# Expert layers of a hybrid block: rows fetched in column pieces and turned on VectorE

## The chip, the cores and the metric

One NeuronCore of one Trainium2 chip runs the whole program. The metric is the device time of one execution in microseconds; the kernel before was run three times. The engines named here: TensorE (PE; its weight loads are PEld), VectorE (DVE), ScalarE (ACT), GpSimd (POOL) and SyncE (SP), which only issues DMAs and waits.

## The reference, cut to what matters

```python
x = x + linear_attention(layernorm(x))      # 8 batches x 512 tokens x 128
x = x + ffn(layernorm(x))                   # expert layer one
x = x + fast_weight_memory(layernorm(x))    # delta rule over 256-step scan, 16 heads
x = x + ffn(layernorm(x))                   # expert layer two

def ffn(h):                                 # E = 8 experts, F = 512
    g = softmax(h @ Wr)
    w, idx = top_k(g, 2)
    w = w / sum(w)
    out = relu(h @ W1[e]) @ W2[e]           # for each expert e
    return sum over the two chosen of w * out
```

Everything is float32.

## The kernel before

Four stages follow each other: linear attention, expert layer one, the delta memory (`delta_memory`, four groups `g` of tokens, with a triangular solve on VectorE for each), and expert layer two. x stays in SBUF throughout.

In an expert layer every token is sent twice, once for each chosen expert, as a row of 130 floats (128 of data, the weight, the number of its place in the output) by indirect DMA into `expert_rows` in HBM, sorted by expert. The rows are then worked on in 71 blocks of 128. For block j:

- `fetch` (L1255, SP): reads from a table in SBUF where the block starts, waits that the slot is free, and issues one DMA that brings 128 rows of 130 floats into `blk` (20 slots). Tokens lie on the partitions.
- `turn` (L1284, TensorE): transposes the 128 data columns into a PSUM bank (L1289); `turned` (L1316, ScalarE) copies that to `blkT` in SBUF (L1319).
- `take` (L1327, VectorE, in layer two every other one ScalarE): copies the expert's W1 to `w1_now`.
- `hidden` (L1291, TensorE): four products of 128x128 with W1 (L1298); `relu` on ScalarE (L1324).
- `output` (L1302, TensorE): four products with the expert's W2, picked by a dynamic slice (L1309); `weigh` on ScalarE scales by the row's weight (L1339).
- `scatter` (GpSimd, L1271): an indirect DMA writes the rows to their places in `expert_parts`.

The order of each engine is written out by hand. TensorE runs `turn` three blocks and `hidden` two blocks ahead of `output`. VectorE does the routing of the last tokens between the blocks, GpSimd sends their rows (L276) paced by how many `hidden` are done (`begun`), and SP waits at blocks 40 (layer one) and 24 and 40 (layer two) for the next part of the block table and for those sends. From block 31 or 32 on SP also stores eight tails of filler rows (L325). SP, TensorE and VectorE each read the table for themselves.

In the delta memory `keys_and_queries(g)` computes 32 tiles on TensorE, turned into features by ScalarE and VectorE (L2194), with pair products between them. On VectorE the steps of `solve(m, i)` run partly between these tiles (BESIDE), partly before them (the calls in the main list), with normalizations whose roots GpSimd computes.

Of the kernel before, what the change touches and what calls it, by code (L numbers as in the profile page):

```python
# [11 lines left out]
P = 128  # L12
# [647 lines left out]
def linear_attention(K, C, A, inp, normd, rows, parts):  # L660
# [3 lines left out]
    with ExitStack() as ctx:  # L664
# [78 lines left out]
        block_table = BlockTable(K, C, "f", rows, rn_flat[:, ExpertLayer.BLOCK_SLOTS * ROW:][:, 0:1280], ((0, A_FULL), (A_FULL, BLOCKS)))  # L743
        ffn = ExpertLayer(K, C, ctx, "f", 0, rows, parts, homes, wide_bank[0:2], ring, wide_bank[2:4])
        later = phiqT[1][:, :, :].rearrange("p a n -> p (a n)")
# [54 lines left out]
        def _(pe):  # L800
# [145 lines left out]
            over_batches(body)  # L946
            ffn.turn(pe, 0)
            ffn.turn(pe, 1)
            ffn.weights_loaded(pe)
            pe.wait_ge(y_added, LAST)  # L950
            ffn.hidden(pe, 0)
            ffn.turn(pe, 2)
            ffn.hidden(pe, 1)
            for j in range(BLOCKS):
                if j + 3 < BLOCKS:
                    ffn.turn(pe, j + 3)
                if j + 2 < BLOCKS:
                    ffn.hidden(pe, j + 2)
                ffn.output(pe, j)
                if j in (3, 5, 8):  # L960
                    route_slot(LAST - 1)
                    (router.turn, router.score, router.rank)[(3, 5, 8).index(j)](pe, LAST - 1)
                elif j in (11, 13, 16):
                    route_slot(LAST)
                    (router.turn, router.score, router.rank)[(11, 13, 16).index(j)](pe, LAST)

        @block.scalar
        def _(act):
# [39 lines left out]
            over_batches(body)  # L1008
            ffn.turned(act, 0)
            ffn.turned(act, 1)  # L1010
            ffn.relu(act, 0)
            ffn.turned(act, 2)
            ffn.relu(act, 1)
            for j in range(BLOCKS):
                if j + 3 < BLOCKS:
                    ffn.turned(act, j + 3)
                if j + 2 < BLOCKS:
                    ffn.relu(act, j + 2)
                ffn.weigh(act, j)
                if j == 3:  # L1020
                    router.turned(act, LAST - 1)
                elif j == 7:
                    router.exponent(act, LAST - 1)
                elif j == 11:
                    router.turned(act, LAST)
                elif j == 15:
                    router.exponent(act, LAST)
# [64 lines left out]
        def _(dve):  # L1092
# [92 lines left out]
            for j in range(W1_AHEAD):  # L1185
                ffn.take(dve.tensor_copy, dve, j)
            add_output(LAST - 1)
            route_slot(LAST - 1)
            router.statistics(dve, LAST - 1)
            for j in range(BLOCKS):  # L1190
                if j + W1_AHEAD < BLOCKS:
                    ffn.take(dve.tensor_copy, dve, j + W1_AHEAD)
# [25 lines left out]
class ExpertLayer:  # L1218


    BLOCK_SLOTS = SLOTS
    FLOATS = {"blkT": HID_SLOTS * P, "hidT": HID_SLOTS * FC * P, "w1_now": W1_SLOTS * FF}

    def __init__(self, K, C, ctx, tag, n_use, rows, parts, homes, t_bank, hid_bank, y_bank):
        self.K, self.C, self.rows, self.parts = K, C, rows, parts
# [5 lines left out]
        self.w1_now = homes["w1_now"].rearrange("p (u c) -> p u c", u=W1_SLOTS)  # L1231
        self.t_bank, self.hid_bank, self.y_bank = t_bank, hid_bank, y_bank
        self.F = C["ffn_sems"]
# [21 lines left out]
    def fetch(self, sp, j):  # L1255
        b, u = self.slot(j)
        row = sp.value_load(self.C["table"][0:1, 0, j:j + 1], min_val=0, max_val=UNUSED)
        if j >= SLOTS:
            sp.wait_ge(self.F["y_stored"][u // 2], self.of_pair(u // 2, j // SLOTS))
        sp.dma_start(self.blk[u], self.rows[bass.ds(row, P), :]).then_inc(self.F["blk_in"][u // 2], 16)  # L1260

# [21 lines left out]

    def turn(self, pe, j):  # L1284
        b, u = self.slot(j)
        pe.wait_ge(self.F["blk_in"][u // 2], self.of_pair(u // 2, j // SLOTS + 1))
        if b >= 2:
            pe.wait_ge(self.F["blkT_ready"], b - 1)
        pe.transpose(self.t_bank[j % 2][:, 0:P], self.blk[u][:, 0:DIM], self.C["ident"][:, :]).then_inc(self.F["blkT_done"], 1)  # L1289

# [23 lines left out]


    def turned(self, act, j):  # L1316
        b = self.first + j
        act.wait_ge(self.F["blkT_done"], b + 1)
        act.copy(self.blkT[:, b % HID_SLOTS, :], self.t_bank[j % 2][:, 0:P]).then_inc(self.F["blkT_ready"], 1)  # L1319

# [70 lines left out]
def delta_memory(K, C, cd, gd, inp, rows, parts, out):  # L1391
# [6 lines left out]
    with ExitStack() as ctx:  # L1398
# [76 lines left out]
        router = Router(K, C, ctx, "g_route", r_bank, None, None, rows, late_sents)  # L1475
        ffn = ExpertLayer(K, C, ctx, "g", 1, rows, parts, homes, (s_bank, g_bank[0]), ring[0:2], ring[2:4])
        block_table = BlockTable(K, C, "g", rows, exps[:, :, :].rearrange("p a n -> p (a n)"),
# [21 lines left out]

        LATE_VALUES = 14  # L1500

# [92 lines left out]
        def _(pool):  # L1594
# [94 lines left out]
            j = NT  # L1689
            for r, b, between in ((5, 10, 3), (6, 18, 0), (7, 26, 0)):  # L1690
                for k in range(between):
# [12 lines left out]
            for j in range(j, BLOCKS):  # L1704
                ffn.begun(pool, 34 + (j - 19) * 37 // 52)
                ffn.scatter(pool, j)

        @block.tensor
        def _(pe):
# [13 lines left out]

            def late_values(m):

                for k in range(LATE_VALUES, 16):
                    pe.wait_ge(S["kq_ready"], 32 * (m + 1) + 29 + k - LATE_VALUES)
                    project_value(m, k)

            def values(m):  # L1730
                if m == 0:
                    pe.wait_ge(S["kq_ready"], 32)
                else:
                    pe.wait_ge(S["outT_ready"], 16 * m)
                for k in range(LATE_VALUES if m + 1 < NG else 16):
                    if k == 8 and m + 1 < NG:
# [23 lines left out]
            def keys_and_queries(g):  # L1760
# [43 lines left out]
                for p in range(PAIRS):  # L1804
                    if p + 1 < PAIRS:
                        project(p + 1)
                    elif g > 0:
                        late_values(g - 1)
                    products(p)
# [53 lines left out]
            for m in range(NG):  # L1863
# [3 lines left out]
                mix_values(m)  # L1867
            pe.wait_ge(S["sums_read"], NG)
            ffn.turn(pe, 0)
            ffn.weights_loaded(pe)  # L1870
            ffn.hidden(pe, 0)
            pe.wait_ge(S["att_read"], NG)
            ffn.turn(pe, 1)
            ffn.turn(pe, 2)
            ffn.hidden(pe, 1)
            for j in range(BLOCKS):
                if j + 3 < BLOCKS:
                    ffn.turn(pe, j + 3)
                if j + 2 < BLOCKS:
# [7 lines left out]
        def _(act):  # L1887
# [10 lines left out]
            def values(m):  # L1898
                if m == 0:
                    act.wait_ge(S["own_step"], 2)  # L1900
                    act.wait_ge(S["parts_added"], 6)
                for k in range(LATE_VALUES if m + 1 < NG else 16):
                    if k == 8 and m + 1 < NG:
# [14 lines left out]
            def keys_and_queries(g):  # L1918
# [13 lines left out]
                for n in range(32):  # L1932
# [4 lines left out]
                    if n % 4 == 3 and n >= 4:  # L1937
                        gram_copy(n // 4 - 1)
                for k in range(LATE_VALUES if g > 0 else 16, 16):
                    copy_value(g - 1, k)  # L1940
                gram_copy(PAIRS - 1)
# [50 lines left out]
            for j in range(W1_AHEAD):  # L1992
                take(j)
            ffn.turned(act, 0)
            ffn.turned(act, 1)
            ffn.relu(act, 0)
            ffn.turned(act, 2)
            ffn.relu(act, 1)
            for j in range(BLOCKS):
                if j + 3 < BLOCKS:  # L2000
                    ffn.turned(act, j + 3)
                if j + 2 < BLOCKS:
# [12 lines left out]
        def _(dve):  # L2015
# [98 lines left out]
            def build(m, q):  # L2114
# [3 lines left out]
                if n >= 2:  # L2118
# [7 lines left out]
            SOLVE_PARTS = 8 + T  # L2126
            BEFORE = {1: 1, 2: 11, 3: 7}
            BESIDE = {1: (3, 5, 7, 9, 10, 11, 12, 13, 14, 15, 16, 17, 18, 19, 20), 2: (1, 4, 6, 8, 10),
                      3: (1, 3, 4, 6, 8, 9, 10, 12, 13)}

# [149 lines left out]

            for i in range(7):
                solve(1, i)
            residual(0)
            normalize(2)
            statistics(3)
            output_statistics(0)
            output_normalize(0)
            for i in range(7, BEFORE[2]):
                solve(1, i)
            keys_and_queries(2)  # L2290
# [3 lines left out]
            place(0)  # L2294
            solve(2, 1)
            solve(2, 2)
            choose(1)
# [3 lines left out]
            place(1)  # L2301
            for i in range(3, 6):
                solve(2, i)
            output_normalize(1)
            for i in range(6, BEFORE[3]):
                solve(2, i)
            keys_and_queries(3)
# [23 lines left out]
            for j in range(W1_AHEAD):  # L2331
                take(j)
            place(4)
            residual(3)
            route_statistics(5)
            output_statistics(3)
            for j in range(BLOCKS):
                if j + W1_AHEAD < BLOCKS:
                    take(j + W1_AHEAD)
# [37 lines left out]
def build(nc, a):  # L2377
# [9 lines left out]
    with ExitStack() as ctx:  # L2387
# [35 lines left out]
        }  # L2423
        C["ffn_sems"] = {name: K.sem(f"e_{name}") for name in ("blkT_done", "blkT_ready", "w1_ready", "w1_copied", "hid_done", "hid_ready", "y_done",
                                                               "y_ready")}
# [36 lines left out]
```

## Time and profile before

| | us |
|---|---|
| median of 3 runs | 1005.59 (1002.29 to 1007.55) |
| the profiled execution | 1003.51 |
| its span | 1001.8 |
| PE busy | 923.7 (92%) |
| DVE busy | 542.0 (54%) |
| ACT busy | 543.0 (54%) |
| POOL busy | 369.1 (37%) |
| mean granted TensorE clock | 0.980 |

The page's busy times are sums over four stages that have different limits; expert layer one lies at about 296 to 443 us of the span, layer two at 819 to 980. An engine's timeline shows each instruction's start and length; for SP, whose work isn't counted as busy, the listing of a line's instructions gives their durations.

### The profile page before, as it was taken

What the parts mean: (1) busy time and instruction counts of PE and PEld (TensorE: products, weight loads), DVE (VectorE), ACT (ScalarE), POOL (GpSimd) and SP (SyncE); (2) the same over time, 40 slices, a digit from 0 to 9 for tenths busy, and PEclk for the clock granted to TensorE, in tenths of its full rate; (3) what the DMA queues carried; (4) which work ended last, traced back from release to release, by engine and by line L of the source; (5) the groups of instructions that cost most, each with busy time, mean ns of one, the idle gap of its engine ahead of it and who ended that gap; (6) DMA issues with size and microseconds to landing.
All of it is one profiled execution on the core that took longest, in us unless ns stands there. A gap on an engine that the chain in (4) does not pass through costs nothing.

```text
span 1001.8 us, 31573 instructions
## 1 busy us (share of the span) xinstructions
PE 923.7 (92%) x11919; PEld 689.3 (69%) x11919; DVE 542.0 (54%) x1912; ACT 543.0 (54%) x1082; POOL 369.1 (37%) x387
## 2 busy tenths in 40 slices
PE   6999999999999999969998998999899999988990
PEld 6446655665689999965543674576458699988990
DVE  4236455354576532217579558775986787740104
ACT  2543343424305555536666666785578576666760
POOL 1300312331234776642140202123332447776760
PEclk9999999999999999989999999999999999999995
DMA  8844314413413233223020220120016413233317
GB/s 215 227 87 86 73 44 99 107 31 84 102 31 86 80 92 94 59 81 103 3 85 3 66 66 1 46 90 18 15 57 202 121 40 82 63 95 86 95 39 252
DMA packets 83508, 82.77 MB, mean 83 GB/s; under 512 B 12335, under 2 KB 64388, under 8 KB 82848
## 3 DMA queue, kind: packets, MB, share of 16 engines
q1 hardware_dynamic: 68864, 58.30, 22.4%
q0 software_dynamic: 10176, 19.04, 6.1%
q10 hardware_dynamic: 4320, 3.41, 1.2%
q8 instruction: 99, 1.62, 0.7%
q14 instruction: 49, 0.40, 0.1%
HBM read 53.96 MB, written 27.64 MB: 81 GB/s over the span
## 4 chain that ended last, share of the span: by engine, by line
PE 74%; DVE 11%; issue 5%; ACT 4%; DMA 3%; POOL 2%; SPq 1%; DVEq 0%; POOLq 0%; ACTq 0%
PE b_ring L1776 7%; PE a_ring L1298 6%; PE a_wide L1309 6%; PE a_ring L820 6%; PE a_ring L824 6%; PE a_wide L838 5%; PE b_ring L1298 5%; PE a_y L879 4%; PE b_ring L1309 4%; PE b_g L1825 4%; PE b_g L1798 4%; PE b_ring L1720 3%; PE b_ring L1840 2%; DVE b_kq L2194 2%; ACT early L1952 2%
## 5 line engine op out<-in xcount | busy, mean ns | idle before, releaser
L1776 PE MATMUL b_ring<-b_hT,b_qkT 128*128 128x512 f32 x256 | 122.4, 615 | 9.6 <-DVE b_kq L2194 8.8
L2194 DVE SCALAR_TENSOR_TENSOR b_kq<-b_exp,b_ring 128x512 f32<-128x512 f32 x128 | 83.0, 683 | 35.6 <-ACT b_exp L1936 33.9
L276 POOL DMA_INDIRECT expert_rows<-f_route_sent,f_route_place_id x64 | 62.7, 979 | 97.6 <-DVE f_route_place_id L232 50.9
L1936 ACT ACTIVATE b_exp<-b_ring 128x512 f32<-128x512 f32 x128 | 73.7, 602 | 36.9 <-PE b_ring L1776 21.8
L1776 PEld LDWEIGHTS b_ring<-b_hT,b_qkT 128*128 128x128 f32 x256 | 45.9, 192 | 66.9 <-issue 40.9
L977 ACT ACTIVATE phik<-a_ring 128x512 f32<-128x512 f32 x64 | 38.2, 597 | 81.4 <-PE a_ring L820 81.4
L276 POOL DMA_INDIRECT expert_rows<-g_route_sent,g_route_place_id x48 | 52.6, 1096 | 75.6 <-PE b_ring L1840 28.5
L1298 PE MATMUL b_ring<-b_v,b_kq 128*128 128x128 f32 x568 | 75.2, 275 | 0.6 <-issue 0.4
L1298 PE MATMUL a_ring<-phik 128*128 128x128 f32 x568 | 75.1, 275 | 0.5 <-ACT phik L1319 0.5
L1309 PE MATMUL b_ring<-wide,b_v 128*128 x568 | 75.0, 276 | 0.0
L1309 PE MATMUL a_wide<-wide,phiqT 128*128 x568 | 74.7, 275 | 0.0
L1271 POOL DMA_INDIRECT expert_parts<-phiqT,a_rn_wide x59 | 59.6, 1010 | 39.4 <-ACT phiqT L1339 14.8
L1298 PEld LDWEIGHTS b_ring<-b_v,b_kq 128*128 128x128 f32 x568 | 69.2, 192 | 1.1 <-issue 0.6
L1298 PEld LDWEIGHTS a_ring<-phik 128*128 128x128 f32 x568 | 69.1, 192 | 0.7 <-issue 0.7
L1309 PEld LDWEIGHTS b_ring<-wide,b_v 128*128 128x128 f32 x568 | 69.0, 192 | 0.2
L1309 PEld LDWEIGHTS a_wide<-wide,phiqT 128*128 128x128 f32 x568 | 69.0, 192 | 0.0
L1825 PE MATMUL b_g<-b_oT,b_outT 128*128 128x128 f32 x512 | 64.8, 281 | 4.1 <-ACT b_outT L1964 3.9
L1333 DVE COPY phik<-wide 128x512 f32 x71 | 30.0, 427 | 67.6 <-PE a_ring L1298 59.7
L1271 POOL DMA_INDIRECT expert_parts<-b_v,b_hT x56 | 55.5, 990 | 27.5 <-issue 13.5
L1825 PEld LDWEIGHTS b_g<-b_oT,b_outT 128*128 128x128 f32 x512 | 59.3, 192 | 6.4 <-ACT b_outT L1964 4.6
L820 PE MATMUL a_ring<-feat_k,a_xnT 128*128 128x512 f32 x128 | 60.8, 610 | 0.8 <-ACT a_xnT L971 0.8
L824 PE MATMUL a_ring<-a_xnT,feat_q 128*128 128x512 f32 x128 | 61.2, 616 | 0.0
(332 smaller groups left out, 1813.1 us busy)
## 6 DMA issues: line engine op xcount, KB each, us to landing
a_rn_wide<-norm_compact SPq DMA_DIRECT2D x28, 512.0 KB, 8.4
wide<-in_L_ffn_W SPq DMA_DIRECT2D x32, 256.0 KB, 5.6
a_rn_wide<-expert_rows SPq DMA_DIRECT2D x71, 65.0 KB, 2.0
b_coef<-gram_compact SPq DMA_DIRECT2D x4, 1024.0 KB, 4.8
early<-expert_parts SPq DMA_DIRECT2D x16, 256.0 KB, 5.1
b_hT<-expert_rows SPq DMA_DIRECT2D x56, 65.0 KB
x<-in_L_attn_a_x SPq DMA_DIRECT2D x8, 256.0 KB, 4.6
early<-expert_parts SPq DMA_DIRECT2D x4, 512.0 KB, 5.8
```

The source lines that it names most:

```text
L276: pool.indirect_dma_start(self.rows, bass.IndirectOffsetOnAxis(self.place_id[:, k, n:n + 1], 0), self.sent[:, n, k, :], None).then_inc(sel ...
L820: ins = pe.matmul(bank[:, :], xnT[par][:, n * P:(n + 1) * P], A["feat_k"][:, half * 512:half * 512 + 512], start=True, stop=True)
L824: ins = pe.matmul(bank[:, :], A["feat_q"][:, p * P:(p + 1) * P], xnT[par][:, :], start=True, stop=True)
L838: ins = pe.matmul(wide_bank[half][:, :], xn[par][:, n, :], phik[:, n, half * 512:half * 512 + 512], start=(n == 0), stop=(n == NT - 1))
L879: ins = pe.matmul(y_of(t)[:, n * P:(n + 1) * P], phiqT[par][:, p, n * P:(n + 1) * P], kv[par][:, p, 0:DIM], start=(p == 0), stop=(p == PAI ...
L1271: pool.indirect_dma_start(self.parts, bass.IndirectOffsetOnAxis(self.blk[u][:, DIM + 1:ROW].bitcast(U32), 0), self.y[u], None, bounds_chec ...
L1298: ins = pe.matmul(self.hid_bank[j % 2][:, f * P:(f + 1) * P], self.w1_now[:, b % W1_SLOTS, f * P:(f + 1) * P], self.blkT[:, b % HID_SLOTS, ...
L1309: ins = pe.matmul(self.y_bank[j % 2][:, 0:P], self.hidT[:, b % HID_SLOTS, f, :], self.C["w2"][:, bass.ds(e, 1), f, :].rearrange("p a c -> ...
L1776: pe.matmul(ring[n % 4][:, :], w, hT[:, g % 2, half * 512:half * 512 + 512], start=True, stop=True)\
L1825: ins = pe.matmul(g_bank[t // 4][:, (t % 4) * P:(t % 4 + 1) * P], outT[:, p % 2, t, :, :], C["b_oT"][:, p, :], start=(p == 0 and t % 4 == ...
L1936: act.activation(exps[:, n % EXPS, :], ring[n % 4][:, :], ACT.Exp, bias=-1.0).then_inc(S["exp_ready"], 1)
L2194: dve.scalar_tensor_tensor(out=kq[:, p % 2, half:half + FOURS // 2, slot:slot + T * FOUR], in0=exps[:, n % EXPS, :].rearrange("p (a n) -> ...
```

## The change

Fetching: a block's row DMA becomes five, all on SP. Four bring 32 columns each, from all 128 rows, so arranged that 32-row groups stand beside each other: piece a lands on partitions 32a to 32a + 31 as four runs of 32 floats, with row v of each group on partition v. The fifth brings the last two columns as before. VectorE's transpose, which turns 32x32 blocks in place of each other, then yields the whole 128x128 transpose, from SBUF to SBUF. TensorE's `turn`, its PSUM banks and ScalarE's `turned` go. VectorE runs three turns ahead; each waits for five times the former count of DMAs, and for `hidden` four blocks back.

Order: in the delta memory two value projections of group 0 move to the end of `keys_and_queries(0)`; some solving steps of groups 1 and 2 move ahead of or between normalizations, and group 2 has two more before `keys_and_queries(3)`. GpSimd's scatters in layer two are paced by other blocks.

```diff
@@ ExpertLayer
+    SIDE = 32
+    FETCHES = P // SIDE + 1
+    TURN_AHEAD = 3
 def fetch(self, sp, j):
-        sp.dma_start(self.blk[u], self.rows[bass.ds(row, P), :]).then_inc(self.F["blk_in"][u // 2], 16)
+        S = self.SIDE
+        for a in range(P // S):
+            sp.dma_start(self.blk[u][a * S:(a + 1) * S, 0:DIM].rearrange("v (b c) -> v b c", c=S),
+                         self.rows[bass.ds(row, P), a * S:(a + 1) * S].rearrange("(b v) c -> v b c", v=S))\
+                .then_inc(self.F["blk_in"][u // 2], 16)
+        sp.dma_start(self.blk[u][:, DIM:ROW], self.rows[bass.ds(row, P), DIM:ROW]).then_inc(self.F["blk_in"][u // 2], 16)
-    def turn(self, pe, j):
+    def turn(self, dve, j):
         b, u = self.slot(j)
-        pe.wait_ge(self.F["blk_in"][u // 2], self.of_pair(u // 2, j // SLOTS + 1))
-        if b >= 2:
-            pe.wait_ge(self.F["blkT_ready"], b - 1)
-        pe.transpose(self.t_bank[j % 2][:, 0:P], self.blk[u][:, 0:DIM], self.C["ident"][:, :]).then_inc(self.F["blkT_done"], 1)
+        dve.wait_ge(self.F["blk_in"][u // 2], self.FETCHES * self.of_pair(u // 2, j // SLOTS + 1))
+        if b >= HID_SLOTS:
+            dve.wait_ge(self.F["hid_done"], b - HID_SLOTS + 1)
+        dve.transpose(self.blkT[:, b % HID_SLOTS, :], self.blk[u][:, 0:DIM]).then_inc(self.F["blkT_ready"], 1)
-    def turned(self, act, j):
-        b = self.first + j
-        act.wait_ge(self.F["blkT_done"], b + 1)
-        act.copy(self.blkT[:, b % HID_SLOTS, :], self.t_bank[j % 2][:, 0:P]).then_inc(self.F["blkT_ready"], 1)
@@ vector, both layers, in the loop over the blocks
             for j in range(BLOCKS):
+                if j + ffn.TURN_AHEAD < BLOCKS:
+                    ffn.turn(dve, j + ffn.TURN_AHEAD)
                 if j + W1_AHEAD < BLOCKS:
@@ gpsimd, layer two
-            for r, b, between in ((5, 10, 3), (6, 18, 0), (7, 26, 0)):
+            for r, b, between in ((5, 10, 3), (6, 20, 3), (7, 28, 0)):
-                ffn.begun(pool, 34 + (j - 19) * 37 // 52)
+                ffn.begun(pool, 36 + (j - 22) * 5 // 7)
@@ delta memory
-        LATE_VALUES = 14
+        LATE_VALUES, FIRST_VALUES = 14, 2
+        def values_beside(g):
+            return (0, 0, FIRST_VALUES) if g == 0 else (g - 1, LATE_VALUES, 16)
+        def values_between(m):
+            return FIRST_VALUES if m == 0 else 0, LATE_VALUES if m + 1 < NG else 16
-            BEFORE = {1: 1, 2: 11, 3: 7}
+            BEFORE = {1: 1, 2: 11, 3: 9}
-                      3: (1, 3, 4, 6, 8, 9, 10, 12, 13)}
+                      3: (1, 3, 4, 6, 8, 9, 10)}
@@ vector, delta memory: groups 1 and 2
-            for i in range(7):
+            for i in range(9):
                 solve(1, i)
             residual(0)
             normalize(2)
             statistics(3)
             output_statistics(0)
+            for i in range(9, BEFORE[2]):
+                solve(1, i)
             output_normalize(0)
-            for i in range(7, BEFORE[2]):
-                solve(1, i)
...
-            solve(2, 1)
-            solve(2, 2)
+            for i in range(1, 7):
+                solve(2, i)
```

## Rows read from the trace of the kernel before

**Rows 1.** The page's part 1: busy us, share of span, instructions.
```profile
PE 923.7 (92%) x11919; PEld 689.3 (69%) x11919; DVE 542.0 (54%) x1912; ACT 543.0 (54%) x1082; POOL 369.1 (37%) x387
```

**Rows 2.** Stretches of both layers: length, busy us (x instructions), clock, DMA share, GB/s.
```profile
299.60:438.00 138.40, 137.91 (x1236) 137.51 (x1236) 48.73 (x181) 80.70 (x216) 87.45 (x86) 1.00 0.28 77
826.00:977.00 151.00, 142.41 (x1260) 140.57 (x1258) 56.71 (x252) 99.27 (x252) 106.55 (x106) 1.00 0.28 76
```

**Rows 3.** Timeline, layer one, one block: start us, us, instruction, [idle before].
```profile
340.20 0.14 PEld L1289 LDWEIGHTS a_wide<-ident,a_rn_wide 128*128 128x128 f32 x1
...
340.32 0.97 PEld L1298 LDWEIGHTS a_ring<-phik 128*128 128x128 f32 x8
340.42 1.06 PE L1298 MATMUL a_ring<-phik 128*128 128x128 f32 x8
...
341.52 0.60 ACT L1324 ACTIVATE phiqT<-a_ring 128x512 f32<-128x512 f32 x1 [0.48 <-PE a_ring L1298]
...
342.10 0.14 PEld L1289 LDWEIGHTS a_wide<-ident,a_rn_wide 128*128 128x128 f32 x1
```

**Rows 4.** Waits of 299 to 440 us: who, for whom, us, times, longest.
```profile
PEld a_wide L1289 <- DMA a_rn_wide<-expert_rows: 0.2, 1, 0.2
```

**Rows 5.** Timeline of SP's queue, first fetches of layer one and layer two.
```profile
296.48 32.52 SPq L1260 DMA_DIRECT2D a_rn_wide<-expert_rows  x30
...
819.01 15.78 SPq L1260 DMA_DIRECT2D b_hT<-expert_rows  x15
```

**Rows 6.** Instructions of L1257 and L1260: ns min/median/max, first and last start.
```profile
L1257 SPq TENSOR_LOAD <-table x142: 262/270/474, 295.5 to 949.4; - x142
L1257 SPq FUSED_REGOPS  x142: 152/152/179, 296.0 to 949.7; - x142
...
L1260 SPq FUSED_REGOPS  x142: 37/37/48, 296.3 to 951.8; - x142
L1260 SPq MOVE a_rn_wide<-expert_rows x71: 29/29/38, 296.4 to 410.7; - x71
L1260 SPq DMA_DIRECT2D a_rn_wide<-expert_rows x71: 332/333/382, 296.5 to 410.8; - x71
```

**Rows 7.** Instructions of L1309, the same columns.
```profile
L1309 PEldq FUSED_REGOPS  x568: 46/46/60, 303.5 to 974.7; - x190
```

**Rows 8.** Issues of SP's other DMAs (L1561, L418, L1546, L1554, L1525), the same columns.
```profile
L1561 SPq DMA_DIRECT2D early<-expert_parts x4: 360/818/1542, 454.6 to 456.8; - x4
...
L418 SPq DMA_DIRECT2D wide<-in_L_ffn_W x16: 433/444/1655, 29.2 to 775.8; - x16
...
L1546 SPq DMA_DIRECT2D mix_compact<-b_mix x16: 569/614/1043, 551.9 to 788.8; - x16
...
L1554 SPq DMA_DIRECT2D b_mix_tok<-mix_compact x8: 624/636/1614, 556.6 to 792.3; - x8
...
L1525 SPq DMA_DIRECT2D gram_compact<-wide x32: 637/637/830, 505.2 to 760.7; - x32
```

**Rows 9.** The page's part 6: a layer-one fetch, KB each, median us to landing.
```profile
a_rn_wide<-expert_rows SPq DMA_DIRECT2D x71, 65.0 KB, 2.0
```

**Rows 10.** The chain that ended last, ends of both layers: start us, us, what.
```profile
438.91 0.38 ACT phiqT L1339
439.59 0.98 POOL expert_parts L1271
...
440.88 2.09 DMA expert_parts<-phiqT,a_rn_wide
...
977.49 2.09 DMA expert_parts<-b_v,b_hT
```

**Rows 11.** VectorE's instructions by line: busy us, mean ns, idle before.
```profile
L2222 DVE STREAM_TRANSPOSE b_sums<-b_prod 128x288 f32<-128x288 f32 x4 | 1.9, 479 | 0.1
```

**Rows 12.** DMA queues in 300 to 400 us: packets, MB, share of 16 engines.
```profile
q1 hardware_dynamic: 9840, 4.55, 19.7%
```

**Rows 13.** TensorE's waits in 443 to 822 us, the columns of rows 4.
```profile
PE b_ring L1776 <- DVE b_kq L2194: 8.8, 10, 2.6
```

More of the change, by code:

```diff
@@ L743, in linear_attention @@
         block_table = BlockTable(K, C, "f", rows, rn_flat[:, ExpertLayer.BLOCK_SLOTS * ROW:][:, 0:1280], ((0, A_FULL), (A_FULL, BLOCKS)))
-        ffn = ExpertLayer(K, C, ctx, "f", 0, rows, parts, homes, wide_bank[0:2], ring, wide_bank[2:4])
+        ffn = ExpertLayer(K, C, ctx, "f", 0, rows, parts, homes, ring, wide_bank[2:4])
         later = phiqT[1][:, :, :].rearrange("p a n -> p (a n)")
@@ L946, in _ @@
             over_batches(body)
-            ffn.turn(pe, 0)
-            ffn.turn(pe, 1)
             ffn.weights_loaded(pe)
@@ L951, in _ @@
             ffn.hidden(pe, 0)
-            ffn.turn(pe, 2)
             ffn.hidden(pe, 1)
             for j in range(BLOCKS):
-                if j + 3 < BLOCKS:
-                    ffn.turn(pe, j + 3)
                 if j + 2 < BLOCKS:
@@ L1008, in _ @@
             over_batches(body)
-            ffn.turned(act, 0)
-            ffn.turned(act, 1)
             ffn.relu(act, 0)
-            ffn.turned(act, 2)
             ffn.relu(act, 1)
             for j in range(BLOCKS):
-                if j + 3 < BLOCKS:
-                    ffn.turned(act, j + 3)
                 if j + 2 < BLOCKS:
@@ L1186, in _ @@
                 ffn.take(dve.tensor_copy, dve, j)
+            ffn.turn(dve, 0)
             add_output(LAST - 1)
+            for j in range(1, ffn.TURN_AHEAD):
+                ffn.turn(dve, j)
             route_slot(LAST - 1)
@@ L1221, with __init__ @@
     BLOCK_SLOTS = SLOTS
+    SIDE = 32
+    FETCHES = P // SIDE + 1
+    TURN_AHEAD = 3
     FLOATS = {"blkT": HID_SLOTS * P, "hidT": HID_SLOTS * FC * P, "w1_now": W1_SLOTS * FF}
-    def __init__(self, K, C, ctx, tag, n_use, rows, parts, homes, t_bank, hid_bank, y_bank):
+    def __init__(self, K, C, ctx, tag, n_use, rows, parts, homes, hid_bank, y_bank):
         self.K, self.C, self.rows, self.parts = K, C, rows, parts
@@ L1231, in __init__ @@
         self.w1_now = homes["w1_now"].rearrange("p (u c) -> p u c", u=W1_SLOTS)
-        self.t_bank, self.hid_bank, self.y_bank = t_bank, hid_bank, y_bank
+        self.hid_bank, self.y_bank = hid_bank, y_bank
         self.F = C["ffn_sems"]
@@ L1475, in delta_memory @@
         router = Router(K, C, ctx, "g_route", r_bank, None, None, rows, late_sents)
-        ffn = ExpertLayer(K, C, ctx, "g", 1, rows, parts, homes, (s_bank, g_bank[0]), ring[0:2], ring[2:4])
+        ffn = ExpertLayer(K, C, ctx, "g", 1, rows, parts, homes, ring[0:2], ring[2:4])
         block_table = BlockTable(K, C, "g", rows, exps[:, :, :].rearrange("p a n -> p (a n)"),
@@ L1722, in project_value, with spare_values @@
                     .then_inc(S["v_full"], 1)
-            def late_values(m):
-                for k in range(LATE_VALUES, 16):
-                    pe.wait_ge(S["kq_ready"], 32 * (m + 1) + 29 + k - LATE_VALUES)
+            def spare_values(g):
+                m, first, end = values_beside(g)
+                for k in range(first, end):
+                    pe.wait_ge(S["kq_ready"], 32 * g + 29 + k - first)
                     project_value(m, k)
@@ L1734, in values @@
                     pe.wait_ge(S["outT_ready"], 16 * m)
-                for k in range(LATE_VALUES if m + 1 < NG else 16):
+                for k in range(*values_between(m)):
                     if k == 8 and m + 1 < NG:
@@ L1806, in keys_and_queries @@
                         project(p + 1)
-                    elif g > 0:
-                        late_values(g - 1)
+                    else:
+                        spare_values(g)
                     products(p)
@@ L1867, in _ @@
                 mix_values(m)
-            pe.wait_ge(S["sums_read"], NG)
-            ffn.turn(pe, 0)
             ffn.weights_loaded(pe)
             ffn.hidden(pe, 0)
-            pe.wait_ge(S["att_read"], NG)
-            ffn.turn(pe, 1)
-            ffn.turn(pe, 2)
             ffn.hidden(pe, 1)
             for j in range(BLOCKS):
-                if j + 3 < BLOCKS:
-                    ffn.turn(pe, j + 3)
                 if j + 2 < BLOCKS:
@@ L1898, in values @@
             def values(m):
[L1899 to L1902, printed above, removed]
+                for k in range(*values_between(m)):
                     if k == 8 and m + 1 < NG:
@@ L1938, in keys_and_queries @@
                         gram_copy(n // 4 - 1)
-                for k in range(LATE_VALUES if g > 0 else 16, 16):
-                    copy_value(g - 1, k)
+                if g == 0:
+                    act.wait_ge(S["own_step"], 2)
+                    act.wait_ge(S["parts_added"], 6)
+                m, first, end = values_beside(g)
+                for k in range(first, end):
+                    copy_value(m, k)
                 gram_copy(PAIRS - 1)
@@ L1993, in _ @@
                 take(j)
-            ffn.turned(act, 0)
-            ffn.turned(act, 1)
             ffn.relu(act, 0)
-            ffn.turned(act, 2)
             ffn.relu(act, 1)
             for j in range(BLOCKS):
-                if j + 3 < BLOCKS:
-                    ffn.turned(act, j + 3)
                 if j + 2 < BLOCKS:
@@ L2301, in _ @@
             place(1)
-            for i in range(3, 6):
+            for i in range(7, BEFORE[3]):
                 solve(2, i)
             output_normalize(1)
-            for i in range(6, BEFORE[3]):
-                solve(2, i)
             keys_and_queries(3)
@@ L2333, in _ @@
             place(4)
+            for j in range(ffn.TURN_AHEAD):
+                ffn.turn(dve, j)
             residual(3)
@@ L2337, in _ @@
             for j in range(BLOCKS):
+                if j + ffn.TURN_AHEAD < BLOCKS:
+                    ffn.turn(dve, j + ffn.TURN_AHEAD)
                 if j + W1_AHEAD < BLOCKS:
@@ L2423, in build @@
         }
-        C["ffn_sems"] = {name: K.sem(f"e_{name}") for name in ("blkT_done", "blkT_ready", "w1_ready", "w1_copied", "hid_done", "hid_ready", "y_done",
+        C["ffn_sems"] = {name: K.sem(f"e_{name}") for name in ("blkT_ready", "w1_ready", "w1_copied", "hid_done", "hid_ready", "y_done",
                                                                "y_ready")}
```

## The prediction

> **What bounds the kernel now.** I read the page's busy line first: TensorE is busy 92% of 1001.8 us [rows 1]. That is an average, so I went next to the two expert layers, the only stages that the first half of the change touches. In layer one TensorE is busy 137.9 of 138.4 us at a granted clock of 1.00 (the 2.4 GHz level), in layer two 142.4 of 151.0, while VectorE, ScalarE and GpSimd are between a third and 70% busy [rows 2]. The timeline of one block gives the period [rows 3]: TensorE's loads run from one transpose (340.20) to the next (342.10), 1.90 us. Between 340.20 and 340.32 lies the transpose, so it owns 0.12 us of TensorE's queue although its own row lasts longer, since matmuls are pipelined. The other 1.78 us are `hidden` and `output`. In the waits TensorE's transposes lost 0.2 us to a fetch in all of layer one [rows 4]. Fetching is hidden now, and the next question is by how much. The answer is in SP's queue, which is easily overlooked because DMA issues are not counted as busy: in layer one 30 fetches went out in 32.52 us, in layer two 15 in 15.78 us [rows 5], so a fetch costs SP (32.52 - 0.33) / 29 = 1.11 us, against a block's 1.90. SP has a reserve of 0.79 us per block, no more.
>
> **SP's queue, the part that decides.** What the 1.11 us hold [rows 6]: table load 0.270, bounds 0.152, an assertion, one register operation for the address 0.037, a MOVE 0.029, the issue 0.333, and some 0.045 between instructions (1.11 less 0.84 for the six, by six). The head, up to the address, is then 0.58, and one DMA with an address of its own 0.037 + 0.029 + 3 x 0.045 + issue = 0.20 + issue, here 0.53. The change issues five DMAs where one was: four pieces and the rest of two columns. Is the address worked out again for each? `output` slices one dynamic expert four ways, and its line has 568 register operations for 142 blocks, one a slice [rows 7], so I take yes; the floor is no, 0.333 + 0.045 = 0.38 for each further DMA.
>
> The issue of a piece is not in the trace: 32 partitions, in each four runs of 128 B. Nearest rows [rows 8]: with several runs and all 128 partitions, 0.360 (at its least, L1561) and 0.444 (L418); with several runs on fewer partitions 0.614 (32, L1546), 0.636 (64, L1554), 0.637 (8, L1525). No issue of SP's in these rows is under 0.3 us. The piece is nearest to the last three, and I take 0.60; the ends are 0.333, as the plain fetch, and 0.637.
>
> Per fetch, c: forecast 0.58 + 4 x 0.80 + 0.53 = **4.31 us**. With pieces at 0.444: 0.58 + 4 x 0.64 + 0.53 = 3.67; at 0.360: 3.35; all five at 0.333: 3.23; no second address as well: 1.11 + 4 x 0.38 = 2.63. Pieces at 0.637: 4.46. All of these are above 1.90, so SP becomes the bound in both layers whichever row is right. Twenty slots ahead don't help: fetching starts at 296.48, and the first transpose waits for fetch 0, so there is no stock to live on.
>
> **When the layers then end.** SP starts a little before its first issue (0.74) and does 71 fetches and eight tails (the same instructions, 1.11 each); behind the last issue (which begins 0.38 before SP is done) come landing 2.0 [rows 9], turn about 0.25, `hidden` and `output` 1.06 each, ReLU 0.60 [rows 3], weigh 0.38, scatter 0.98, its landing 2.09 [rows 10], with seven handovers of about 0.2: 10 us. Layer one: 296.48 - 0.74 + 71c + 8.9 - 0.38 + 10 = 314.3 + 71c, now 440.88 + 2.09 = 442.97 [rows 10]. Layer two: 819.01 in place of 296.48 gives 836.8 + 71c, now 977.49 + 2.09 = 979.58. Together 142c - 271.5, so **+340 us** at 4.31.
>
> **What TensorE and ScalarE are spared.** 142 transposes at 0.12 are 17 us at most, and 142 copies of ScalarE. That is the whole prize if fetching stays hidden; under an SP-bound stage it is nothing, as TensorE's 1.78 us fit inside 4.31, even at the lower clock level, where they would be 3.56.
>
> **VectorE's turn.** The transpose of 128x288 took 0.479 [rows 11], so 128 columns are about 0.213 at that rate, 0.25 with a start: 18 us a layer beside 49 to 57 busy of 138 to 151 [rows 2]. Hidden. But the turn waits for a landing, and behind it on VectorE stand the W1 copies, routing and the block table; for these wait TensorE, GpSimd's sends, and SP itself at its table waits. The tightest is layer two's fetch 40, behind sends that wait for `hidden` of block 35: SP needs 5c = 22 us and eight tails' share in between, the chain about 7 for landing, turn, `hidden` and send plus the send's landing. Free, and the later GpSimd scatters (behind block 36 where fetch 42 needs them) too.
>
> **The DMA engines.** In 300 to 400 us SP's queue moved 9840 packets in 19.7% of 16 engines, 32 ns each [rows 12]. A fetch becomes 640 data packets and 80 for its semaphores: 720 x 32 / 16 = 1.44 us of each engine a block, an upper bound for shorter packets. Under c. The Trainium skill ("DMA: Bandwidth & Descriptors", Specifications) names 512 B as the least for line rate, with a read-modify-write below it; that rule speaks against pieces of 128 B. If each data packet cost double here, the same sum would be 2.7 us, which only the lowest c would feel.
>
> **The solving order.** Two value projections of group 0 go beside its last pair, and solving steps fill VectorE's waits for roots. TensorE lost 8.8 us to keys and queries in that stage, in ten pieces [rows 13]. I take -3 us, with -6 to +3 as bounds.
>
> **Sum.** The profiled execution took 1003.51 (span 1001.8 and 1.7 around it), 2.1 under the median of the three runs. 1003.5 + 340 - 3 = **1340 us**.
>
> **Rivals.**
> 1. SP-bound, but with cheap pieces: the run of 128 B costs as on 128 partitions. c is 3.23 to 3.67: 142c - 271.5 is +187 to +250, so 1187 to 1250. For it: the plain fetch and L1561. Against it: every multi-run row with fewer partitions. Chance 0.32.
> 2. One address serves the five DMAs, with cheap pieces: c 2.63 to 3.0, 1099 to 1152. Against it: rows 7. Chance 0.05.
> 3. Pressure: the generator or the queue holds a later issue up, as in L1561, whose four issues have a median of 0.818 and a worst of 1.542 [rows 8]. By the code each of those moves 8 x 128 rows of 512 B, a piece 128 runs of 128 B. With pieces at 0.75, c is 4.9 and the time 1425. Chance 0.07.
> 4. The other side: further issues cost SP nearly nothing, and TensorE stays the bound. It decides below c = 1.78, thus at (1.78 - 1.11) / 4 = 0.17 us a DMA, half of the cheapest issue in the rows. Then the layers give back 17 us and the order 3: 984. The Trainium skill ("DMA: Bandwidth & Descriptors", Issuing engines are not separate DMA queues) calls the sequencer's time to initiate a DMA "usually small relative to the DMA itself", which is this case; 0.333 against a landing of 2.0 agrees with the words, but issues add up in one queue where landings overlap. Chance 0.04. That the gain and a partial SP bound cancel to within 0.5%: 0.01.
>
> **Chances and range.** Forecast 0.51. The measurement tells about 0.5% from no change. Faster 0.04, same 0.01, slower 0.95. From rival 1's lower end, 1185, to 1375, which covers pieces at 0.637 (1362) and the order's bounds: it leaves out rivals 2 to 4, 0.17.
>
> **What would show it.** In SP's queue, L1260's DMAs back to back with some 4.3 us from one table load to the next; the piece's issue near 0.60 (rival 1: 0.33 to 0.44); one register operation and one MOVE for each DMA. TensorE about 40% busy in the layers, waiting for VectorE's `blkT`, VectorE's turn waiting for `expert_rows`. Layer one ends near 620. If the turns' waits are short and TensorE's period is 1.78, rival 4 is right and the sum has failed at the price of an issue.

## The result, and the profile after

The changed kernel takes **1201.83 us** (median of 10 runs, 1198.0 to 1207.57) where the one before takes 1007.05 (10 runs beside them): a ratio of 1.195, 95% interval 1.192 to 1.198. The profiled execution took 1199.1, its span 1197.4. That lies in the range of the prediction, but not at its forecast of 1340.

The first view is the page: busy shares, and the chain of work that ended last, by engine and line.

```profile
PE 982.1 (82%) x11777; PEld 734.7 (61%) x11777; DVE 576.5 (48%) x2054; ACT 519.9 (43%) x940; POOL 363.2 (30%) x387
...
PE 42%; SPq 32%; issue 12%; DVE 6%; DMA 4%; ACT 2%; POOL 2%; POOLq 0%; DVEq 0%; ACTq 0%
SPq L1260 19%; PE b_ring L1784 7%; SPq L1255 5%; SPq L1263 5%; PE a_ring L820 5%; PE a_ring L824 5%; PE a_wide L838 5%; PE a_y L879 4%; PE b_ring L1727 4%; PE b_g L1806 3%; PE b_g L1833 2%; DVE b_kq L2191 2%; PE b_ring L1848 1%; PE a_wide L849 1%; PE a_wide L858 1%
```

SP's queue, which had 1% of that chain, now has 32%, nearly all of it on the fetch's lines: the pieces (L1260), the table load (L1255) and the rest (L1263). The stretches of both layers, in the columns of [rows 2] (length, busy time of TensorE, its weight loads, VectorE, ScalarE and GpSimd, clock, DMA share, GB/s):

```profile
299.60:548.00 248.40, 167.50 (x1170) 159.58 (x1169) 69.78 (x255) 69.66 (x146) 88.20 (x89) 0.88 0.24 44
921.00:1176.00 255.00, 178.93 (x1365) 170.97 (x1365) 78.95 (x355) 92.17 (x188) 107.39 (x107) 0.87 0.25 47
```

TensorE, busy 137.9 of 138.4 us before, is busy two thirds of the time, at a lower granted clock, and no other engine has filled up. The waits of layer one (TensorE's, then VectorE's) say for whom:

```profile
PE a_ring L1302 <- DVE phik L1293: 69.9, 34, 4.0
...
DVE phik L1293 <- DMA a_rn_wide<-expert_rows: 144.3, 36, 7.0
```

TensorE waits for VectorE's turn, and the turn waits for rows to land; in [rows 4] that wait was 0.2 us. While it fetches, SP itself waits for nobody. Before, it ran ahead at times, and its fetches then waited for a slot until a scatter had landed:

```profile
SPq L1260 <- DMA expert_parts<-b_v,b_hT: 13.8, 12, 5.9
...
SPq L1260 <- DMA expert_parts<-b_v,b_kq: 8.7, 5, 3.4
...
SPq L1260 <- DMA expert_parts<-phiqT,a_rn_wide: 8.5, 5, 3.2
```

After, the same list of waits has none of a fetch for a slot, in either layer. So nothing behind the fetch, TensorE at its lower clock included, held SP up. SP's queue, in the timeline of layer one:

```profile
342.47 1.81 SPq L1260 DMA_DIRECT2D a_rn_wide<-expert_rows  x4
344.46 0.35 SPq L1263 DMA_DIRECT2D a_rn_wide<-expert_rows  x1
345.57 1.82 SPq L1260 DMA_DIRECT2D a_rn_wide<-expert_rows  x4
347.57 0.35 SPq L1263 DMA_DIRECT2D a_rn_wide<-expert_rows  x1
348.68 1.81 SPq L1260 DMA_DIRECT2D a_rn_wide<-expert_rows  x4
```

From one block's first piece to the next there are 3.10 us (342.47 to 345.57), where [rows 5] had 1.11; TensorE needs 1.78. What that time holds, as instructions of a line (ns min/median/max, first and last start):

```profile
L1260 SPq FUSED_REGOPS  x568: 37/37/48, 296.2 to 1163.4; - x190
...
L1260 SPq DMA_DIRECT2D a_rn_wide<-expert_rows x284: 316/317/1532, 296.4 to 536.7; - x142
...
L1263 SPq DMA_DIRECT2D a_rn_wide<-expert_rows x71: 351/352/1187, 298.4 to 537.2; - x71
```

The address is worked out for each of the pieces (568 register operations for 142 blocks), and a piece costs 0.317 us to issue. With its address, a piece takes 0.50 us of SP's queue: from the first of four to the rest there are 1.99 (342.47 to 344.46). The ends of the two layers, from the timeline (the next stage's first load) and the chain:

```profile
548.42 0.95 SPq L1350 DMA_DIRECT2D wide<-expert_parts  x2
```
```profile
1174.02 2.08 DMA expert_parts<-b_v,b_hT
```

Layer one hands over at 548.4 for 443.4 before, 105 us later. The first fetch of layer two is issued at 920.5 for 819.0, 101.5 later, so the stage between gave back 3.5; layer two's last rows land at 1176.1 for 979.6, another 95 us.

### The profile page after: what moved, and what is told of

Same layout as the page of the kernel before. It is cut to its first block, busy times and chain, and to the rows that moved or that the text cites. A ratio compares the mean times of both kernels' runs of the same rounds, so it can differ in the third digit from the quotient of the medians.

```text
span 1197.4 us, 32989 instructions
## 1 busy us (share of the span) xinstructions
PE 982.1 (82%) x11777; PEld 734.7 (61%) x11777; DVE 576.5 (48%) x2054; ACT 519.9 (43%) x940; POOL 363.2 (30%) x387
## 3 DMA queue, kind: packets, MB, share of 16 engines
q10 hardware_dynamic: 4320, 3.41, 1.0%
## 4 chain that ended last, share of the span: by engine, by line
PE 42%; SPq 32%; issue 12%; DVE 6%; DMA 4%; ACT 2%; POOL 2%; POOLq 0%; DVEq 0%; ACTq 0%
SPq L1260 19%; PE b_ring L1784 7%; SPq L1255 5%; SPq L1263 5%; PE a_ring L820 5%; PE a_ring L824 5%; PE a_wide L838 5%; PE a_y L879 4%; PE b_ring L1727 4%; PE b_g L1806 3%; PE b_g L1833 2%; DVE b_kq L2191 2%; PE b_ring L1848 1%; PE a_wide L849 1%; PE a_wide L858 1%
## 5 line engine op out<-in xcount | busy, mean ns | idle before, releaser
L1302 PE MATMUL a_ring<-phik 128*128 128x128 f32 x568 | 94.3, 319 | 74.3 <-DVE phik L1293 69.9
L1302 PE MATMUL b_ring<-b_v,b_kq 128*128 128x128 f32 x568 | 93.8, 317 | 72.1 <-DVE b_v L1293 71.5
L1302 PEld LDWEIGHTS a_ring<-phik 128*128 128x128 f32 x568 | 83.9, 227 | 81.0 <-DVE phik L1293 76.3
L1302 PEld LDWEIGHTS b_ring<-b_v,b_kq 128*128 128x128 f32 x568 | 82.8, 224 | 79.1 <-DVE b_v L1293 78.3
L1323 ACT ACTIVATE phiqT<-a_ring 128x512 f32<-128x512 f32 x71 | 42.4, 597 | 152.3 <-PE a_ring L1302 149.3
L1323 ACT ACTIVATE b_v<-b_ring 128x512 f32<-128x512 f32 x71 | 42.3, 596 | 116.2 <-PE b_ring L1302 114.1
L1293 DVE STREAM_TRANSPOSE phik<-a_rn_wide 128x128 f32<-128x128 f32 x71 | 21.9, 308 | 144.4 <-DMA a_rn_wide<-expert_rows 144.3
L1313 PE MATMUL b_ring<-wide,b_v 128*128 x568 | 88.9, 308 | 0.0
L1313 PEld LDWEIGHTS b_ring<-wide,b_v 128*128 128x128 f32 x568 | 82.7, 224 | 0.5 <-issue 0.2
L1293 DVE STREAM_TRANSPOSE b_v<-b_hT 128x128 f32<-128x128 f32 x56 | 17.1, 307 | 112.4 <-DMA b_hT<-expert_rows 96.8
```

The lines of the kernel that those rows point to most:

```text
L1302: ins = pe.matmul(self.hid_bank[j % 2][:, f * P:(f + 1) * P], self.w1_now[:, b % W1_SLOTS, f * P:(f + 1) * P], self.blkT[:, b % HID_SLOTS, ...
L1313: ins = pe.matmul(self.y_bank[j % 2][:, 0:P], self.hidT[:, b % HID_SLOTS, f, :], self.C["w2"][:, bass.ds(e, 1), f, :].rearrange("p a c -> ...
L1323: act.activation(self.hidT[:, b % HID_SLOTS, :, :], self.hid_bank[j % 2][:, :].rearrange("p (f n) -> p f n", f=FC), ACT.Relu).then_inc(sel ...
```

## The experiments

Theory: SP's own time to issue sets the layers, with the price of each DMA in SP's queue. Rivals: VectorE's turn with its waits; short packets on the DMA engines, or whatever else lies behind the issue.

**Order alone.** The delta memory's hunks of the diff on the kernel before. GpSimd's new pacing in layer two isn't among them; it stands in the runs that are made from the changed kernel, and wasn't tried by itself.

```diff
+            BEFORE = {1: 1, 2: 11, 3: 9}
+            for i in range(9):
                 solve(1, i)
             residual(0)
...
```

> Only the delta memory's order is changed; fetching and TensorE's turn stay as before. The stage between the expert layers (last store of layer one to first fetch of layer two) was 376.0 us before and 372.3 after. Theory 'the two halves are independent': about 3.7 us less than before, some 0.4%. Rival 'the stage only looked shorter because the layer before it ended differently': no change, within 1 us.

998.84 us beside 1007.26: ratio 0.992 (0.989 to 0.994), a gain of some 8 us. It needs nothing of the fetch's change, and it is larger than the 3.7 us expected from two traces. Where in the stage it arises isn't shown: this kernel's profiled execution was its longest, 1006.

**Five DMAs, TensorE's turn.**

```diff
-        sp.dma_start(self.blk[u], self.rows[bass.ds(row, P), :])...
+        for lo, hi in ((0, 32), (32, 64), (64, 96), (96, DIM), (DIM, ROW)):
+            sp.dma_start(self.blk[u][:, lo:hi], self.rows[bass.ds(row, P), lo:hi])...
...
```

> Before, with only the fetch split: five DMAs by columns (four of 32, one of 2) into the ordinary layout; TensorE still turns, VectorE has no turn. Theory 'SP's queue': a fetch costs 0.57 + 5 x about 0.50 to 0.53 = 3.1 to 3.2 us of SP, so the layers stretch as after the change and the time is 1195 to 1225. Rival 'VectorE's turn, its landing waits and what stands behind them': fetching stays hidden, about 1005. Rival 'short packets on the DMA engines': slow as well, about 1200, so this run speaks only on the first rival.

1222.06 us (ratio 1.213, 1.206 to 1.220). Nothing was moved to VectorE here, and the loss is there in full. It is 20 us more than after: 8 of them are the order, and 9 are four issues at 0.333 where a piece has 0.317, 142 times; the other 3 lie within the interval.

**One DMA, VectorE's turn (one_dve).**

```diff
-    FETCHES = P // SIDE + 1
+    FETCHES = 1
-        for a in range(P // S): ...
+        sp.dma_start(self.blk[u], self.rows[bass.ds(row, P), :])...
```

> After, with one plain DMA for a fetch; VectorE's turn stays, so the 32x32 blocks aren't moved to their places and the values differ. Theory 'SP's queue' and rival 'short packets': a fetch costs SP 1.11, TensorE is the bound again at about 1.78 a block: 1003.5 - 17 - 3.7 = 983, between 980 and 992. Rival 'VectorE's turn': stays far above 1005, towards 1200.

990.52 us (ratio 0.983, 0.977 to 0.989). VectorE's turn, with GpSimd's new pacing, is a gain, 8.3 us against order alone. This kernel leaves out the moving of the 32x32 blocks and so doesn't compute the layer; the same holds for two_packets, two_plain, three and halves below. Its fetches wait for slots again (18.4 us in all), as before the change. TensorE's weight loads in this kernel's timeline of layer one:

```profile
400.68 0.97 PEld L1297 LDWEIGHTS a_ring<-phik 128*128 128x128 f32 x8
401.57 0.97 PEld L1308 LDWEIGHTS a_wide<-wide,phiqT 128*128 128x128 f32 x8
402.46 0.97 PEld L1297 LDWEIGHTS a_ring<-phik 128*128 128x128 f32 x8
```

A block has 1.78 us (400.68 to 402.46), the 0.12 of [rows 3] is saved. That makes 17 us for 142 blocks; about half was given back, some of it to waits of TensorE for the turn:

```profile
PE a_ring L1297 <- DVE phik L1288: 2.8, 2, 1.6
```
```profile
PE b_ring L1297 <- DVE b_v L1288: 4.4, 4, 1.9
```

**Two DMAs, 640 short packets (two_packets).**

```diff
-        for a in range(P // S): ...
+        sp.dma_start(self.blk[u][:, 0:DIM].rearrange("p (b c) -> p b c", c=S),
+                     self.rows[bass.ds(row, P), 0:S].unsqueeze(1).to_broadcast([P, P // S, S]))...
         sp.dma_start(self.blk[u][:, DIM:ROW], self.rows[bass.ds(row, P), DIM:ROW])...
```

> After, with two DMAs for a fetch: one that fills all 128 partitions with four runs of 128 B each (the first 32 columns four times over, so the values differ) and the rest of two columns. The data packets are as many and as short as after the change, 640 a block, the issues two for five. Theory 'SP's queue': 0.57 + 2 x 0.52 = 1.6 us of SP, under TensorE's 1.78, so 980 to 995. Rival 'short packets on the DMA engines': about 1200 as after. Rival 'VectorE's turn': about 1200.

1007.42 us (ratio 1.000, 0.997 to 1.003): as many packets as after the change, and 194 us less. But it isn't the 980 to 995 that I expected: 17 us over one DMA. Its issue:

```profile
L1259 SPq DMA_DIRECT2D a_rn_wide<-expert_rows x71: 382/388/852, 296.4 to 433.7; - x71
```

The price is 0.388 and not 0.333, and from the first of these issues to the 71st there are 137.3 us, 1.96 a fetch with tails and long issues. I had compared 1.6, without these, with TensorE's 1.78. No fetch waited for a slot here, so SP was still the bound. The next run asks whether the packets had a part.

**Two DMAs, one run a partition (two_plain).**

```diff
-        for a in range(P // S): ...
+        for lo, hi in ((0, DIM),):
+            sp.dma_start(self.blk[u][:, lo:hi], self.rows[bass.ds(row, P), lo:hi])...
         sp.dma_start(self.blk[u][:, DIM:ROW], self.rows[bass.ds(row, P), DIM:ROW])...
```

> As two_packets, but its first DMA is one run of 512 B a partition: 256 data packets a block for 640, and the same two issues. Theory 'SP's queue': 0.57 + 0.40 + 0.333 + 0.351 = 1.65 us and the same stalls and tails, within 10 us of two_packets' 1007 and over 997. Rival 'the packets made two_packets slower than one_dve': 988 to 994, as one_dve.

998.34 us (ratio 0.993, 0.991 to 0.996), 8 over one DMA with 256 packets for its 128, and 9 under two_packets. Its issue has 0.338, and its second DMA 0.333 where that of two_packets has 0.368. The two differences, 142 times, are 12 us, so SP's longer issues cover the 9 and leave the packets no time of their own behind the issue. Whether the shorter runs are what lengthens the issue isn't separated.

**Three DMAs (three).**

```diff
+        for lo, hi in ((0, 64), (64, DIM)):
+            sp.dma_start(self.blk[u][:, lo:hi], self.rows[bass.ds(row, P), lo:hi])...
```

> After, with three DMAs for a fetch in the ordinary layout (columns 0 to 63, 64 to 127, the rest; the blocks aren't moved to their places, so the values differ). Theory 'SP's queue': 0.57 + 3 x 0.20 + 2 x 0.333 + 0.351 = 2.19 us, over TensorE's 1.79; with the two-DMA run's stalls and tails the layers end at 296.4 + 71 x 2.19 + 17 + 10 and 819 in place of 296.4, thus 1045 to 1070. Rival 'short packets': 256 B runs, between the one-DMA run and two_packets, 990 to 1007.

1061.85 us (ratio 1.055, 1.050 to 1.060). With VectorE's turn and the new order throughout, one, two, three and five DMAs a fetch thus take 990.5, 998.3, 1061.9 and 1201.8. From three to five it is 139.9 / 2 / 142 = 0.49 us a block for each DMA, the length of a piece in SP's queue (0.50). From one to two it is 8 us in all, as TensorE's 1.78 a block hid most of the second.

**The rest on ScalarE's queue.** The same five DMAs, one of them issued by ScalarE, with its own table load.

```diff
-        sp.dma_start(self.blk[u][:, DIM:ROW], self.rows[bass.ds(row, P), DIM:ROW])...
+    def fetch_rest(self, act, j):
+        row = act.value_load(self.C["table"][0:1, 0, j:j + 1], min_val=0, max_val=UNUSED)
...
+        act.dma_start(self.blk[u][:, DIM:ROW], self.rows[bass.ds(row, P), DIM:ROW])...
```

> After, with one of the five DMAs, the rest of two columns, issued by ScalarE (six blocks ahead, with a table load of its own and SP's waits); packets, layout, bytes and turns are the same. Theory 'it is SP's own time to issue': a fetch falls from 3.11 to 0.57 + 4 x 0.50 = 2.56 us of SP, 142 x 0.55 = 78 us less than after: 1120 to 1135, if ScalarE's 1.1 us a block fit beside its 1.0 of other work. Rival 'what lies behind the issue (rings, DMA engines, HBM) can't take five DMAs in less': within 10 us of after's 1202.

1129.00 us (ratio 1.120, 1.105 to 1.134), 73 less than after, where 78 was expected. The DMA engines and HBM had the same work to do, so the 73 us are SP's side. SP's DMA queue carried a fifth fewer packets here; that the packets in it aren't the cause is shown by two_packets, which has them all. The issue on ScalarE's queue:

```profile
L1283 ACTq DMA_DIRECT2D a_rn_wide<-expert_rows x71: 344/345/416, 296.4 to 497.4; - x71
```

The Trainium skill ("DMA: Bandwidth & Descriptors", Issuing engines are not separate DMA queues) says that issuing from several engines saves only the sequencer's time to initiate a DMA, "usually small relative to the DMA itself". Both parts agree with this case: one issue, 0.345 us, is small beside a landing of 2.0 [rows 9]. Yet the issues add up in one queue, and one of five taken out of it is worth 73 us of 1202.

**Pieces for 12 of 71 blocks.** Every fourth block outside 23 to 40 in pieces and turned by VectorE, the others as before.

```diff
+    def pieced(self, j):
+        return j % 4 == 3 and not 22 < j < 41
```

> The order change with pieces for only 12 of the 71 blocks of a layer (every fourth, none between 23 and 40, where SP also stores tails); these VectorE turns, the others TensorE as before. Theory 'SP's queue': SP's reserve of 0.79 us a block pays for 2.0 us every fourth, so fetching stays hidden and TensorE saves 24 x 0.11 = 2.6 us: 996 to 999 where order alone has 998.8. Rival 'any turn on VectorE makes TensorE wait': 1000 or more.

1001.05 us (ratio 0.995, 0.992 to 0.997), where order alone has 0.992 (0.989 to 0.994). The 996 to 999 of the theory was missed: there is no gain over order alone, and whether it loses can't be told, since the intervals overlap.

**What an issue costs.** Loads added to SP in the linear attention, v partitions with b runs of c floats.

```diff
+ for v, b, c in ((32, 4, 32), (32, 4, 128), (64, 4, 32), (64, 4, 128), (128, 4, 32), (128, 4, 128), ...):
+     sp.dma_start(probe[0:v, 0:b * c].rearrange("v (b c) -> v b c", b=b),
+                  w[0:b * v, 0:c].rearrange("(b v) c -> v b c", v=v)).then_inc(probe_in, 16)
```

> Before, with 36 extra loads on SP in the linear attention, one at a time, each three times: partitions 32, 64 or 128; in each 4 runs of 128 B, 4 of 512 B, one of 2048 B, or 8 of 128 B, all at fixed addresses. They stretch that stage, so the time isn't read, only SP's price of an issue. Theory 'the number of partitions sets it, as I predicted from': 0.57 to 0.64 for several runs on 32 or 64, 0.32 to 0.44 on 128. Rival 'the length of the run sets it': 128 B runs cost 0.32 on any number of partitions, 512 B runs on 32 and 64 about 0.6. Rival 'the fixed address sets it': all about 0.6, where a piece with its address in a register cost 0.317.

Each load was issued and awaited three times. The issues with four runs, by shape, in this order: 32 partitions with 128 B (its first issue, beside a busy queue, left out), 32 with 512 B, 64 with 128 B, 64 with 512 B, 128 with 128 B, 128 with 512 B.

```profile
L764 SPq DMA_DIRECT2D probe<-in_L_ffn_W x2: 312/323/334, 130.8 to 132.4; - x2
...
L764 SPq DMA_DIRECT2D probe<-in_L_ffn_W x3: 311/312/312, 134.2 to 138.0; - x3
...
L764 SPq DMA_DIRECT2D probe<-in_L_ffn_W x3: 595/602/622, 139.9 to 144.5; - x3
...
L764 SPq DMA_DIRECT2D probe<-in_L_ffn_W x3: 595/596/596, 146.9 to 152.6; - x3
...
L764 SPq DMA_DIRECT2D probe<-in_L_ffn_W x3: 368/391/401, 155.7 to 160.0; - x3
...
L764 SPq DMA_DIRECT2D probe<-in_L_ffn_W x3: 367/368/368, 162.1 to 168.0; - x3
```

None of the three theories holds. Between 128 and 512 B the length of a run changes little, and a fixed address does not make the issue 0.60. The number of partitions does most, but not in one direction: 32 cost 0.31, 128 cost 0.37 to 0.39, and 64 cost 0.60. The other shapes have the same order for 32, 64 and 128 partitions: 0.332, 0.495 and 0.353 with one run of 2048 B, and 0.338, 0.627 and 0.396 with eight runs of 128 B (medians of three). So the number of runs has a smaller part.

**Two halves of 64 partitions (halves).** That price, tested in its place: three's bytes and three's number of DMAs.

```diff
-        for a in range(P // S): ...
+        for a in range(2):
+            sp.dma_start(self.blk[u][64 * a:64 * (a + 1), 0:DIM].rearrange("v (b c) -> v b c", c=64),
+                         self.rows[bass.ds(row, P), 64 * a:64 * (a + 1)].rearrange("(b v) c -> v b c", v=64))...
```

> As three, with three DMAs a fetch and the same bytes, but the two large ones land on 64 partitions each (two runs of 256 B) where three has 128 partitions (the blocks aren't moved to their places, so the values differ). Theory 'SP's price of an issue, which the probe has at 0.60 on 64 partitions': 0.57 + 2 x 0.80 + 0.55 = 2.72 us a fetch for three's 2.14: 142 x 0.58 = 82 us over three's 1062, 1130 to 1155. Rival 'the number of DMAs sets it, whatever their shape': 1062, within 10 us.

1148.66 us (ratio 1.139, 1.130 to 1.148), 87 over three. The issue costs 0.609 for 0.333:

```profile
L1259 SPq DMA_DIRECT2D a_rn_wide<-expert_rows x142: 598/609/1683, 298.0 to 511.8; - x142
```

Twice 0.276, 142 times, is 78 us. The rest of two columns, which is the same DMA in both kernels, changed its price too (three's line first, then this kernel's):

```profile
L1260 SPq DMA_DIRECT2D a_rn_wide<-expert_rows x71: 332/333/1293, 297.4 to 466.2; - x71
```
```profile
L1262 SPq DMA_DIRECT2D a_rn_wide<-expert_rows x71: 341/455/1305, 299.6 to 512.6; - x71
```

That is another 17 us, so the medians give 95 where 87 was measured. The price sets the time, and the shape sets most of the price. But an issue's own shape isn't all of it, as the same rest costs 0.12 more behind the two halves; why, stays open.

## Why the prediction was right, and where it was wrong

- **SP becomes the bound, whichever row is right: shown.** Five DMAs with TensorE's turn lose it all, one DMA with VectorE's turn loses nothing, and moving one issue to another queue gives 73 us back. After the change no fetch waits for a slot.
- **One address for each DMA: shown**, by the 568 register operations.
- **The price of a piece: wrong, and the main error.** The step is "The piece is nearest to the last three, and I take 0.60". It measured 0.317, below the lower of my bounds, 0.333. The last three rows [rows 8] had fewer than 128 partitions, and I read that as the reason for their price. The probe shows 0.60 for 64 partitions, the class of L1554, and not for 32. L1546, with 32, and L1525, with 8, differ in that they are stores; whether that or another property sets their 0.614 and 0.637 wasn't tried. So c was 3.10 and not 4.31, 142 x 1.21 = 172 us too much.
- **Rival 1's mechanism** comes nearest with all issues at 0.333 (c of 3.23, 1187), yet not for its reason: a piece does not cost what the same runs cost on 128 partitions (0.37), but less.
- **The end of the layers: too early.** At a c of 3.10 the sum's 142c - 271.5 is 169, the trace has 105 + 95 = 200. SP's row for the rest shows why: from 298.4 to 537.2 it is 3.41 us a block. The tails, which the sum had, are 0.13 of that; 0.18 a block, 13 us a layer, remain. In layer one nine single issues, of 0.79 to 1.53 us, lie 7 us over their medians in all, and ten pauses of 0.34 to 0.35 us between SP's instructions make another 3. The sum had no term for these.
- **That the range held was luck.** With the right price of a piece the same sum gives 1003.5 + 168.7 - 3 = 1169 us, under the range's lower end of 1185. The measured time lies inside mainly because of those 31 us, which the prediction did not foresee. Rival 2's sums are off as well: by the formula c of 2.63 to 3.0 gives 1102 to 1155, not 1099 to 1152.
- **TensorE's and ScalarE's relief: right**, none under an SP bound; and 17 us "at most" was 8 in one_dve. Its reason had less room than stated: TensorE's 3.56 us at the lower clock level would fit inside 4.31, but not inside the measured 3.10. The granted clock had a mean of 0.88 and 0.87 in the layers, yet no fetch waited for a slot, so TensorE did not set the pace.
- **VectorE's turn hidden: right.** It took 0.311, over the 0.25 that I took, and its long waits in layer one were for the DMA:

```profile
L1293 DVE STREAM_TRANSPOSE phik<-a_rn_wide x71: 292/311/313, 303.3 to 539.6; 128x128 f32<-128x128 f32 x71
```

- **The DMA engines: not the bound, right, and with more room than I gave them.** SP's queue in 300 to 400 us, to set beside [rows 12]:

```profile
q1 hardware_dynamic: 21744, 2.07, 17.5%
```

That is 0.175 x 1600 / 21744 = 13 ns a packet for 32 before; the packets are also shorter, 95 B on the mean for 462. The Trainium skill ("DMA: Bandwidth & Descriptors", Specifications) names 512 B as the least for line rate. The trace agrees: 2.07 MB took 17.5% of the engines' time where 4.55 MB took 19.7%, about half the bytes per busy time. A doubled price of a packet isn't seen.
- **The order: right in sign, too small.** 3 us forecast, with 6 as the most, and 8 measured by itself (6 to 11 by the interval).

## What to carry to other kernels

Before splitting a DMA, count the issuing queue's time per loop iteration and set it beside the bound engine's: here 0.50 us for each further DMA in a queue with 0.79 to spare per block. Compare means over the stage, with everything else that the queue does, and not the median period: two DMAs fitted by that period (1.6 for TensorE's 1.78) and were bound in fact (1.96 in two_packets). A price taken from a neighbouring row needs a row that differs in one property; two readings that differ by a factor of two are a reason to widen the forecast, not to choose the nearer.

The shortest time measured is that of one DMA a fetch with VectorE's turn and the new order: 990.5 us, 1.7% under the kernel before, about half of it from the order. But that kernel leaves the 32x32 blocks out of their places, and no run here moves them with one DMA. Of the kernels that compute the layers, order alone is the fastest, with 998.8 us. In these runs VectorE's turn paid only where its rows arrived with one DMA: with two, the time is 998.3, no better than order alone.

## What the runs showed of the hardware that was not expected

SP's time to issue a DMA is not monotone in partitions: 0.31 us at 32, 0.60 at 64, 0.37 to 0.39 at 128, for four runs of 128 or of 512 B. It isn't set by the DMA's own shape alone: the rest, 8 B on each of 128 partitions, costs 0.333 in three, 0.352 after, 0.368 in two_packets and 0.455 in halves. And in SP-bound layers a single issue takes 0.5 to 1.2 us longer every now and then, as one among the four pieces here, in the timeline of after:

```profile
312.55 2.77 SPq L1260 DMA_DIRECT2D a_rn_wide<-expert_rows  x4
...
316.61 1.81 SPq L1260 DMA_DIRECT2D a_rn_wide<-expert_rows  x4
```

2.77 us for four where the next four take 1.81. What holds it up stays open.
